# A two-layer kernel with its opening reordered, idle matrix products added and a bias rounded as a column

### Which function is being tuned?

```python
i = jnp.arange(S); diff = i[None, :] - i[:, None]
band = (diff >= -64) & (diff < 64)
Q, K, V = proj(layernorm(x), Wq, bq), proj(ctx, Wk, bk), proj(ctx, Wv, bv)
attn = softmax(where(band, Q @ K^T / sqrt(32), -1e9))
x = x + (attn @ V) @ Wo.T + bo

# feed-forward: s_x and s_h are maxima over the whole tensor / 255, s_w a maximum per row / 127
s_x = max(layernorm(x)) / 255
xq  = clip(round(layernorm(x) / s_x), 0, 255) * s_x
w1q = clip(round(w1 / s_w1), -128, 127) * s_w1
h   = relu(xq @ w1q.T + round(b1 / (s_x * s_w1)) * (s_x * s_w1))
s_h = max(h) / 255
hq  = clip(round(h / s_h), 0, 255) * s_h
w2q = clip(round(w2 / s_w2), -128, 127) * s_w2
x = x + hq @ w2q.T + round(b2 / (s_h * s_w2)) * (s_h * s_w2)
```

### Which lines change?

- x is loaded ahead of the context; VectorE takes x's statistics ahead of the context's low parts, and normalises x ahead of Wq's low parts.
- K's and Q's second groups and Wo leave the list ahead of the loop and go into units 0, 1, 13 and 14 of the first batch; K's third group goes from unit 0 to unit 3 there. The first scores come after Wv's transposes.
- In units of the last batch that have no other work, TensorE makes six products whose results nobody reads (idle products); more of them stand between the two layers and ahead of the second product.
- b2 is loaded and rounded as a column (128 partitions, 4 values), spread, and turned into a row by TensorE; scale2 is made in one piece.

```diff
@@ -84,15 +84,16 @@
     before_loop = ([("Wk", k) for k in range(KT)] + [("C", t) for t in range(TT)] + [("K", 0)]
                    + [("Wq", k) for k in range(KT)] + [("X", t) for t in range(TT)] + [("Q", 0)]
-                   + [("Wv", k) for k in range(KT)] + [("K", 1), ("V", 0), ("V", 1)]
-                   + [("Wo", k) for k in range(KT)] + [("Q", 1)])
+                   + [("Wv", k) for k in range(KT)] + [("V", 0), ("V", 1)])
     fill = {0: [("K", 2)], 4: [("K", 3)], 5: [("Q", 2)], 6: [("Q", 3)], UN - 1: [("O", 0)]}
     fill_last = {0: [("K", 2)], 5: [("Q", 2)], 8: [("K", 3)], 9: [("Q", 3)],
                  13: [("o", 0)], 14: [("o", 1)], 15: [("o", 2)]}
     fill_back = {1: [("O", 1)], 2: [("O", 2)], 3: [("O", 3)]}
-    fill_first = {0: [("v", 3)], 1: [("v", 2)]}
+
+    fill_first = {0: [("v", 3), ("k", 1)], 1: [("q", 1)], 2: [("v", 2)], 3: [("K", 2)]}
+    small_first = {13: [("Wo", 0), ("Wo", 1)], 14: [("Wo", 2), ("Wo", 3)]}
     fill_next = {7: [("V", 0)], 8: [("V", 1)], 9: [("V", 2)], 10: [("V", 3)], 11: [("K", 0)], 12: [("K", 1)],
                  13: [("Q", 0)], 14: [("Q", 1)]}
@@ -115,12 +116,12 @@
     w1_turn_at = w1_table(15, UN + 1, UN + 3, UN + 5)
     def main_uses(b, u):
-        return ((fill_first if b == 0 else fill_back).get(u, []) + (fill_last if b == B - 1 else fill).get(u, [])
+        return ((fill_first if b == 0 else fill_back).get(u, []) + (fill_last if b == B - 1 else fill if b > 0 or u > 0 else {}).get(u, [])
                 + ([] if b == B - 1 else fill_next.get(u, []))
                 + ([("T", w1_turn_at[b, u])] if (b, u) in w1_turn_at else []))
     def small_uses(b, u):
-        return [] if b == B - 1 else fill_small.get(u, [])
+        return [] if b == B - 1 else fill_small.get(u, []) + (small_first.get(u, []) if b == 0 else [])
     def batch_uses(b):
         return [use for u in range(UN) for use in small_uses(b, u) + main_uses(b, u)]
...
@@ -444,8 +446,8 @@
                              res[:, t, :]).then_inc(x1_out[t], 16)
             sp.dma_start(w_nat["k"][:, :, :], wk.rearrange("(m p) d -> p m d", p=P)).then_inc(w_in["k"], 16)
+            load_x(0)
             load_c(0)
-            load_x(0)
             sp.dma_start(w_nat["q"][:, :, :], wq.rearrange("(m p) d -> p m d", p=P)).then_inc(w_in["q"], 16)
             with nc.allow_non_contiguous_dma(reason="512 biases, once"):
                 for col, vec in ((bq_c, bq), (bk_c, bk)):
...
@@ -700,8 +702,8 @@
             def emptied(i):
                 b, use = ring_uses[i]
-                kinds, signal = {"K": (GROUPS, groups_done), "Q": (GROUPS, groups_done), "T": ("T", w1_placed)
-                                 }.get(use[0], (OTHERS, work_done))
+                kinds, signal = ((GROUPS, groups_done) if use[0] in GROUPS else ("T", w1_placed) if use[0] == "T"
+                                 else (OTHERS, work_done))
                 pe.wait_ge(signal, number(kinds, b, use) + 1)
             def emptied_early(n):
@@ -727,8 +729,8 @@
                         src = c_nat[:, i, cut(k)] if kind == "C" else x_nat[:, i, cut(k)]
                         tr = pe.transpose(bank[:, cut(k)], src, ident[:, :])
                     tr.then_inc(work_ready, 1)
-                elif kind in "KQ":
-                    src = cT if kind == "K" else xT
+                elif kind in GROUPS:
+                    src = cT if kind in "Kk" else xT
                     if i == 0:
                         seen([("C" if kind == "K" else "X", TT - 1), ("W" + kind.lower(), KT - 1)])
                     three(bank, lambda k: pair(W[kind.lower()], every, k, cut(i)),
@@ -756,8 +758,10 @@
                     if c >= 2:
                         pe.wait_ge(groups_done, number(GROUPS, b, ("Q", c)) + 1)
-                    elif isinstance(b, int) and b == 0:
-                        pe.wait_ge(groups_done, 2 * c + 2)
+                    elif b == 0 and c == 1:
+                        pe.wait_ge(groups_done, number(GROUPS, b, ("q", c)) + 1)
+                    elif b == 0:
+                        pe.wait_ge(groups_done, BEFORE_GROUPS)
                     else:
                         pe.wait_ge(groups_done, number(GROUPS, b - 1, ("Q", c)) + 1)
                 if not (isinstance(b, int) and b == 0 and p == 0):
@@ -824,6 +828,11 @@
                     pe.wait_ge(w2_placed, number - 1)
                 turn_tile(wb, number % 2, banks_45[number % 2], number, w2_bf16, w2_turned)
+            def idle_products(n, bank, rows=W["o"][0]):
+
+                for _ in range(n):
+                    pe.matmul(bank, rows[:, 0, 0:P], rows[:, 1, 0:512], start=True, stop=True)
+
             def seen_before(uses):
                 pe.wait_ge(work_done, max(count(before_loop[:before_loop.index(v)], OTHERS) for v in uses) + 1)
@@ -832,7 +841,7 @@
                 if n >= 4:
                     emptied_early(n - 4)
                 work(use, early_bank[n % 4], 0, 0, seen_before)
-                if use == ("Q", 0):
+                if use == ("Wv", KT - 1):
                     scores(0, 0)
             pe.wait_ge(work_done, BEFORE_OTHERS)
@@ -856,6 +865,11 @@
                         elif not last:
                             scores(b + 1, 0)
                     turn_probs(b, u)
+                    if last and not main_uses(b, u):
+
+                        n = min(ring_number[b, use] for v in range(u, UN) for use in main_uses(b, v))
+                        emptied(n - RING)
+                        idle_products(6, work_bank[(n - len(before_loop)) % RING])
                     for use in small_uses(b, u) + main_uses(b, u):
                         fill_work(u, use)
                     values(b, u, parity)
@@ -873,11 +887,14 @@
             for n in range(W2_AHEAD):
                 turn_w2(n)
+                idle_products(4 if n < W2_AHEAD - 1 else 14, banks[:, 0, :])
             pe.wait_ge(work_done, ALL_OTHERS)
             pe.wait_ge(w2_placed, W2_AHEAD)
+            pe.wait_ge(w1_placed, FT)
             for t in range(TT):
                 turn_x(t)
-            pe.wait_ge(w1_placed, FT)
+                if t % 2 == 1:
+                    idle_products(3, banks[:, 0, :], w1T)
             def first_product(n):
                 pe.wait_ge(x_placed, n * TT + TT)
@@ -898,16 +915,21 @@
                 first_product(n)
             pe.wait_ge(w2_placed, W2_PARTS)
-            pe.wait_ge(wide_ready, 1)
-            for m in range(KT):
-                tr = pe.transpose(banks[:, 4, cut(m)], s_w2_wide[:, m, :], ident[:, :])
-            tr.then_inc(row_turned, 1)
+            def turn_row(i):
+
+                pe.wait_ge(wide_ready, i + 1)
+                for m in range(KT):
+                    tr = pe.transpose(banks[:, 4 + i, cut(m)], wide[:, m, :], ident[:, :])
+                tr.then_inc(row_turned, 1)
+
+            turn_row(0)
+            idle_products(14, banks[:, 6, :], w2T)
             pe.wait_ge(acc1_taken, B * FT)
             for k in range(B):
                 if k == 1:
-                    pe.wait_ge(rows_ready, D // P)
+                    pe.wait_ge(rows_ready, 2)
                 if k >= 2:
                     pe.wait_ge(scaled_ready, (k - 1) * TT)
                 for f in range(FT if k < B - 1 else FT - LAST_TILES):
@@ -916,6 +938,8 @@
                         mm = pe.matmul(sum_bank(k, t), hq[:, (k * FT + f) % HQ, cut(t)], w2T[:, f, :],
                                        start=(f == 0), stop=(f == FT - 1))
                     mm.then_inc(hq_used, 1)
+                    if k == 0 and f == 9:
+                        turn_row(1)
             for t in range(TT):
                 for f in range(FT - LAST_TILES, FT):
...
@@ -1011,9 +1035,9 @@
                     act.wait_ge(bq_scaled, 1)
                 if use[0][0] in SPLIT:
                     take_hi(use, n, early_bank[n % 4])
-                elif use[0] in "KQ":
+                elif use[0] in GROUPS:
                     take_group(use, n, early_bank[n % 4])
-                if use == ("K", 1):
+                if use == ("V", 0):
                     exps(0, 0, range(HG))
             def batch(b, first, last):
...
@@ -1266,10 +1290,10 @@
                 dve.tensor_scalar(w1_8[:, :], w1_nat[:, n % 4, :], inv_w1[:, n:n + 1], None, ALU.mult).then_inc(w1_int8, 1)
             for n, use in enumerate(before_loop):
-                if use == ("K", 0):
+                if use == ("C", 0):
                     for t in range(TT):
                         x_stats(0, t)
-                if use == ("X", 0):
+                if use == ("Wq", 0):
                     dve.wait_ge(roots_ready, 1)
                     for t in range(TT):
@@ -1278,13 +1302,13 @@
                 if use == ("Wq", KT - 1):
                     dve.wait_ge(small_in, 32)
                     dve.tensor_scalar(bq_s[:, :], bq_c[:, :], -SCALE, None, ALU.mult).then_inc(bq_scaled, 1)
-                if use[0] not in GROUPS:
```

(64 more changed lines are left out.)

### What did one profiled run look like?

How to read it: one execution, slowest core, us unless ns; L and a number is a source line. 1 busy time by engine, 2 the same in 40 slices (tenths; PEclk the granted TensorE clock), 3 DMA queues, 4 the chain that set the end, 5 groups by cost and what they waited for, 6 DMA issues and landing times.

```text
span 932.9 us, 19309 instructions
## 1 busy us (share of the span) xinstructions
PE 866.2 (93%) x6700; PEld 584.5 (63%) x6724; DVE 736.3 (79%) x2243; ACT 556.7 (60%) x1695; POOL 428.2 (46%) x493
## 2 busy tenths in 40 slices
PE   4879999999999999999999999977789999889997
PEld 4757777777777777777777777745545444334443
DVE  5566778778778888878887987875668888799998
ACT  3445656665565666656666665655467433279983
POOL 2036865875875776686586677654400000000001
PEclk9899999999999999999999999987879999999999
DMA  9400030130231230122032030025256765759983
GB/s 312 162 1 2 25 124 25 58 136 24 70 113 47 69 127 22 48 80 96 31 103 91 24 114 2 13 93 213 58 170 235 240 232 208 262 168 366 349 275 113
DMA packets 49041, 114.24 MB, mean 122 GB/s; under 512 B 7601, under 2 KB 7601, under 8 KB 47921
## 3 DMA queue, kind: packets, MB, share of 16 engines
q1 hardware_dynamic: 48944, 113.01, 35.3%
HBM read 77.87 MB, written 35.13 MB: 121 GB/s over the span
## 4 chain that ended last, share of the span: by engine, by line
PE 58%; DVE 23%; issue 10%; ACT 6%; POOL 1%; DMA 1%; DVEq 0%; ACTq 0%
PE banks L688 20%; PE banks L889 12%; PE banks L916 9%; PE banks L787 5%; PE banks L776 4%; PE banks L806 4%; ACT probs L967 4%; DVE neg_max L1225 3%; DVE banks L1212 3%; DVE pT L1234 3%; PE banks L728 3%; DVE banks L1220 2%; DVE res_stats L1199 1%; PE banks L813 1%; DVE stats L1154 1%
## 5 line engine op out<-in xcount | busy, mean ns | idle before, releaser
L626 POOL TENSOR_TENSOR pT<-pT,sides_T 128x512 f32<-128x512 f32 x128 | 165.7, 1294 | 133.7 <-ACT pT L977 132.4
L967 ACT ACTIVATE probs<-banks,neg_max 128x128 f32<-128x128 f32 x512 | 181.8, 372 | 36.5 <-DVE neg_max L1225 34.0
L635 POOL TENSOR_TENSOR probs<-probs,recip 128x512 f32<-128x512 f32 x128 | 134.4, 1060 | 84.4 <-DVE recip L1230 83.8
L1212 DVE COPY_PREDICATED banks<-below,banks 128x256 f32<-128x256 int32 x256 | 96.5, 423 | 76.0 <-issue 75.5
L977 ACT COPY pT<-banks 128x512 f32<-128x512 f32 x128 | 75.2, 588 | 115.5 <-PE banks L787 115.5
L889 PE MATMUL banks<-xqT,w1T 128*128 128x512 bf16 x498 | 118.0, 385 | 1.7 <-DVE xqT L1379 1.0
L916 PE MATMUL banks<-w2T,hq 128*128 128x512 bf16 x482 | 108.0, 383 | 8.4 <-DVE hq L1461 7.9
L967 ACT ACTIVATION_READ_ACCUMULATOR probs<-banks,neg_max 128x1 f32 x512 | 107.4, 210 | 0.0
L806 PE MATMUL banks<-pT,v 128*32 128x128 f32 x2048 | 85.7, 285 | 22.9 <-DVE pT L1234 22.8
L1225 DVE TENSOR_REDUCE neg_max<-banks 128x2 f32<-128x256 f32 x256 | 95.8, 417 | 0.0
L1234 DVE TENSOR_TENSOR pT<-banks,sides_T 128x512 f32<-128x512 f32 x128 | 87.3, 682 | 5.0 <-ACT pT L977 4.6
(11 more groups left out here) (165 smaller groups left out, 1957.8 us busy)
## 6 DMA issues: line engine op xcount, KB each, us to landing
h_groups<-ring SPq DMA_DIRECT2D x14, 768.0 KB, 3.8
c_nat<-in_ctx SPq DMA_DIRECT2D x8, 1024.0 KB, 7.3
x_rows<-res SPq DMA_DIRECT2D x32, 256.0 KB, 2.0
x_in<-x_rows SPq DMA_DIRECT2D x32, 256.0 KB, 4.0
x_res<-x_rows SPq DMA_DIRECT2D x32, 256.0 KB, 4.7
h_groups<-ring SPq DMA_DIRECT2D x14, 512.0 KB, 2.9
x_nat<-in_x SPq DMA_DIRECT2D x8, 768.0 KB, 5.0
res<-in_x SPq DMA_DIRECT2D x24, 256.0 KB, 3.6
```

Source lines behind the costliest of these rows:

```text
L626: pool.tensor_tensor(pT[:, 2, :].rearrange("p (h q) -> p h q", h=HG), pT[:, 0, :].rearrange("p (h q) -> p h q", h=HG), sides_T[:, 1, :].un ...
L635: pool.tensor_tensor(probs[:, r, :, :], probs[:, r, :, :], recip[:, r, :].unsqueeze(2).to_broadcast([P, HG, P]), ALU.mult).then_inc(probs_ ...
L967: last = act.activation(probs[:, r, h, :], score_bank[h][:, n * 2 * P:n * 2 * P + P], ACT.Exp, scale=-1.0, bias=neg_max[:, r, h:h + 1], ac ...
L1212: last = dve.copy_predicated(four[:, :, 0, :], below[:, :].bitcast(I32).unsqueeze(1).to_broadcast([P, 2, P]), four[:, :, 1, :])
```

### What were the times without the change?

| what | value |
|---|---|
| time, median of three runs | 933.72 us (932.71 to 935.45) |
| the profiled execution's own time | 934.63 us |
| its span | 932.9 us |
| TensorE busy | 866.2 us (93%) |
| VectorE busy | 736.3 us (79%) |
| ScalarE busy | 556.7 us (60%) |
| GpSimd busy | 428.2 us (46%) |
| chain that ended last | TensorE 58%, VectorE 23%, issue 10%, ScalarE 6% |

### What was expected?

TensorE was taken to set the time over most of the span (93% busy), with gains only where it waits or runs at half clock; 4 + 4 + 3 + 4.5 = 15.5 us, so 918 us, range 911 to 926.

### What happened to the run time?

The edit saved 1.6% of the run time.

The changed kernel takes 919.69 us (median of four runs, 918.86 to 920.63); the kernel before took 934.59 us in the runs beside it (932.71 to 935.75). The ratio is 0.9843, with a 95% interval of 0.9821 to 0.9865, so about 15 us are gone.

The account below looks back on a forecast made before the run.

Parts of the forecast that it names:

- the opening: Start of the kernel: x loaded first has its roots done in time, and moved groups fill batch 0's idle stretches; 4 us.
- the last batch: Last batch, 643 to 655 us: six filling products a unit fit mostly into waits for pT, giving full clock; 4 us.
- between the layers: Between the layers: fillers keep the clock, VectorE's chain stays, and first product and x turns gain from full clock; 3 us.
- the second product: Second product's first 64 matmuls: rounding b2 as a 128x4 column removes most of hq's delay; some 4.5 us.

### Why was the prediction right in its sum and wrong in its opening?

The forecast was 918 us, from four terms: 4 us in the opening, 4 in the last batch, 3 between the layers, 4.5 in the second product. The kernel went from 934.59 to 919.69 us. The terms as the two traces have them are -0.2, 6.5, 3.1 and 4.5 us. Two missed, by 4.2 us one way and 2.5 the other, so that the sum came this close is in part luck.

**Main cause.** The largest part of the gain, 6.5 of 14.0 us by the traces, is TensorE's clock in the last batch. In units of that batch that have no projection to do, TensorE waited for probabilities, its granted clock fell from 1.00 to 0.50 (1.2 of 2.4 GHz), and the following work took near twice as long. Six products a unit that nobody reads keep it at 1.00. Without these products alone the changed kernel took 927.35 us instead of 919.69, its last batch 6.7 us longer, at a clock of 0.50 again. The Trainium skill says in "TensorE: Matmul & The Clock Gate", section "HAM oscillation — how this bites in real kernels", of a loop whose products wait for transfers, that TensorE is throttled again during the wait and the next tile starts cold. The waits here are for probabilities; the traces agree, with 0.50 after them. The second part is the rounding of b2 as a column; with b2 rounded in rows again the kernel took 926.77 us, and the stretch of the second product 4.5 us more (of which 1.2 also need the idle products ahead of it).

**Last batch, 4 us forecast, 6.5 measured: the mechanism right, the size off.** The estimate took the half clock from 643 to 655 us only, and put what lay ahead of it at nothing. It was at half from about 622 to 632 us as well, in units 6 to 8; by unit 9 the changed kernel had gained 2.8 us there, and 3.7 after that. That the idle products fit into waits was right: TensorE does more work, and the batch is 6.5 us shorter.

**Between the layers, 3 us forecast, 3.1 measured.** Without the idle products there and ahead of the second product the kernel took 921.74 us, 2.05 more; by the trace this stretch was 1.4 us longer and the second product 1.2. So these products are shown to bring 1.4 of the 3.1 us. Another 0.5 us stands where a wait was moved, which was not run alone. The remaining 1.2 us are half clock, too: the first product's first dozen matmuls took 4.90 us before, 3.80 without the idle products and 2.63 with them. Why the clock stayed low longer before is open.

**Second product, 4.5 us forecast, 4.5 measured.** Four reciprocals of 0.96 us, each with seven more operations on 128 values behind it, became one of 0.19 us on 4 values. TensorE's waits for hq went with them. The forecast put all of it down to the rounding; without the idle products ahead of the second product this stretch takes 123.9 us instead of 122.7, so 1.2 of the 4.5 us hang on the clock as well.

**Opening, 4 us forecast, -0.2 measured: the step that failed.** The medians of four runs each say much the same: of 14.9 us gained, 14.1 lie in the other three terms. That term had two parts.

The first was that loading x ahead of the context takes TensorE's wait for the normalisation away. It does, but a wait ahead of K takes its place: the context lands later (its transposes begin at 13.01 us instead of 10.23), x's statistics stand ahead of the context's low parts, and K's first group starts 3.7 us later, at 18.18 us. Q's first group is ready only 0.4 us sooner. The prediction named both costs and counted 4 us gained all the same. K's group also ran at half clock in this trace (4.61 us); with the same opening, in the run with Wo's transposes one to a unit, it took 3.02 us, so that part is chance. With the old order of x and context put back alone the kernel took 920.61 us, 0.9 more: not 4 us, and too little to be told from nothing.

The second part was that K's and Q's second groups and Wo move into batch 0, "where TensorE has idle stretches around 64 to 70 us". For the two groups that holds: the lead was 8.0 us at the first unit and 6.6 at unit 3. But Wo went to units 13 and 14, at 110 to 125 us, where TensorE had been busy 15.8 of 16 us. Two transposes in one unit fill both work banks, the projection behind them waits for a low part (1.18 and 2.12 us), and after the second wait the clock falls. The two units lost 7.2 us: 3.3 in the waits, 1.9 by twelve products at half clock, the rest in the transposes themselves. With Wo's transposes spread one to a unit over units 1 to 4 the kernel took 914.17 us, 5.5 less; with Wo back ahead of the loop 916.63.

What the move of the two groups brings, with the scores after Wv, was not run alone. As a remainder it is uncertain: the order of x and context brings 0.6 us by the trace, and Wo's move loses 3 to 4.5 (7.2 in the two units, against 4.1 by which the run with Wo ahead of the loop opened later, 1.4 of them ahead of its edit). With -0.2 in all, that leaves some 2 to 4 us for the two groups, an estimate from single traces of an opening that varies by as much.

### What carries over to other kernels?

Date each unit of work in both traces by an instruction that occurs once in it: that shows where a lead is won and where it is given back, when the total looks as forecast. Before work is moved to "where an engine is idle", look up the very unit that it goes to, and how many buffers the units share; here one extra user of a ring of two banks cost its 0.44 us, and two in a row a wait of 1.2 to 2.1 us. Where TensorE must wait a few us, count the half clock after the wait in the price of the wait, and think of products that nobody reads.

### What did the runs show of the hardware that was not expected?

The same opening does not take the same time from run to run. The first copy of pT starts at 44.54 us in the changed kernel, and in four variants with the same opening at 44.20 (no idle products in the last batch), 46.42 (b2 rounded in rows), 43.92 (no idle products between the layers and ahead of the second product) and 42.74 us (Wo one transpose to a unit). In the last of these the granted clock is 1.00 in every window of the first 35 us; in the changed kernel it is 0.52 from 20 to 22 us. So a term of the opening that is smaller than this spread of 3.7 us can't be read from one trace, and a difference that lies far ahead of an edit isn't the edit's. The Trainium skill says in "TensorE: Matmul & The Clock Gate", section "What's actually happening", that the number of cold products of one kernel varies from run to run, since the monitor runs freely. The granted clock agrees: over the first 35 us it was 0.95, 0.90, 0.80, 0.95 and 1.00 in these five traces. The dates do not follow it alone, as the second is earlier than the first.

A wait of 2.12 us for Wo's low part came ahead of a fall of the clock: the granted clock was 0.58 over the next 4 us, and the twelve products took 4.62 us instead of 2.75. After the wait of 1.18 us in the unit ahead it stayed at 1.00. The fall stands at this place in all five traces that have Wo in units 13 and 14, and in neither of the two that have it elsewhere.
